# Scores of the windowed attention: two row tiles of TensorE at once, or all 128 rows one after the other

**Trace summary.** One profiled execution on the slowest core, in us unless ns is written; L12 is line 12 of the kernel. 1 busy time (PEld: TensorE's weight loads), 2 busy tenths in 40 slices (PEclk: granted clock), 3 DMA queues, 4 the chain that ended last, 5 costly groups with the idle time before them and its releaser, 6 DMA issues.

```text
span 312.6 us, 6661 instructions; the slowest of 8 cores (311.7 to 312.6 us)
## 1 busy us (share of the span) xinstructions
PE 295.0 (94%) x2474; PEld 235.4 (75%) x2474; DVE 205.5 (66%) x625; ACT 175.5 (56%) x384; POOL 99.8 (32%) x245
## 2 busy tenths in 40 slices
PE   6989998999989999999999998999999889999995
PEld 4889996999756544464699985999888766665695
DVE  2776578535698963763487457444999945637785
ACT  3645533335656468579964434335444698897731
POOL 4020127501400115327501032530245588364000
PEclk9799999999999999999999999999999999999999
DMA  6994000000000000000000000000000000000011
GB/s 179 292 315 150 3 0 3 0 2 1 2 0 0 0 2 2 1 2 0 2 3 0 2 0 2 0 3 1 2 0 3 1 2 0 2 2 3 0 34 36
DMA packets 2048, 8.24 MB, mean 26 GB/s; under 512 B 224, under 2 KB 992, under 8 KB 1760
## 3 DMA queue, kind: packets, MB, share of 16 engines
q1 hardware_dynamic: 2016, 7.81, 8.3%
HBM read 7.28 MB, written 0.52 MB: 25 GB/s over the span
## 4 chain that ended last, share of the span: by engine, by line
PE 66%; DVE 19%; ACT 8%; issue 4%; POOL 3%; DVEq 0%; ACTq 0%; POOLq 0%
PE psum L566 7%; PE psum L569 7%; PE psum L567 6%; PE psum L669 6%; PE psum L680 6%; DVE big_r L1598 5%; PE psum L786 4%; PE psum L915 3%; PE psum L554 3%; PE psum L750 3%; PE psum L923 3%; PE psum L770 3%; PE psum L898 3%; PE psum L546 2%; PE psum L839 2%
## 5 line engine op out<-in xcount | busy, mean ns | idle before, releaser
L1598 DVE TENSOR_REDUCE big_r<-psum 128x4 fp32r<-128x1024 f32 x32 | 37.5, 1220 | 11.8 <-PE psum L757 11.6
L566 PE MATMUL psum<-big_r,rW_halves 128*128 128x256 f32 x128 | 37.1, 290 | 0.8 <-DVE rW_halves L1438 0.8
L1231 POOL TENSOR_TENSOR rstd<-var_eps,minus_half 128x2 f32<-128x2 f32 (+1 forms) x24 | 18.0, 752 | 56.2 <-DVE var_eps L1381 55.9
L569 PE MATMUL psum<-big_r,rW_halves 128*128 128x256 f32 x128 | 35.8, 279 | 0.0
L567 PE MATMUL psum<-big_r,rW_halves 128*128 128x256 f32 x128 | 35.8, 279 | 0.0
L1088 ACT ACTIVATE hid<-psum 128x1024 f32<-128x1024 f32 x24 | 24.3, 1043 | 3.4 <-PE psum L770 3.1
L566 PEld LDWEIGHTS psum<-big_r,rW_halves 128*128 128x128 f32 x128 | 24.0, 188 | 2.7 <-issue 1.6
L567 PEld LDWEIGHTS psum<-big_r,rW_halves 128*128 128x128 f32 x128 | 24.1, 188 | 0.0
L750 PE MATMUL psum<-kT_r,qT_r 128*128 128x512 f32 x64 | 22.9, 440 | 1.2 <-ACT kT_r L1152 0.6
L569 PEld LDWEIGHTS psum<-big_r,rW_halves 128*128 128x128 f32 x128 | 24.0, 188 | 0.0
L1042 ACT ACTIVATE hid<-psum,w_small 128x160 f32<-128x160 f32 x32 | 10.0, 395 | 21.5 <-PE psum L669 21.5
(11 more groups left out here) (214 smaller groups left out, 789.1 us busy)
## 6 DMA issues: line engine op xcount, KB each, us to landing
w_expert<-w_expert_dram SPq DMA_DIRECT2D x2, 2048.0 KB, 18.1
kT<-w_router_dram SPq DMA_DIRECT2D x2, 512.0 KB, 7.1
qT<-w_quantised_dram SPq DMA_DIRECT2D x1, 576.0 KB, 22.7
w_dense<-w_dense_dram SPq DMA_DIRECT2D x1, 544.0 KB, 22.0
out_dram<-x SPq DMA_DIRECT2D x4, 128.0 KB, 2.4
x<-x_dram SPq DMA_DIRECT2D x1, 384.0 KB, 5.3
kT<-w_router_dram SPq DMA_DIRECT2D x1, 256.0 KB, 4.2
x<-x_dram SPq DMA_DIRECT2D x1, 128.0 KB, 2.8
```

The lines of the kernel that those rows point to most:

```text
L566: pe.matmul(o, weights[0], high, start=start, stop=False)
L569: return pe.matmul(o, weights[0], low, start=False, stop=stop)
L1231: pool.tensor_tensor(rstd[s][:, 0:rows, :], var_eps[s][:, 0:rows, :], minus_half[:, 0:rows, :], ALU.pow) \
L1598: dve.tensor_reduce(qs[s][:, t, 4 * m:4 * m + 4, USED:USED + 1], cols("row_max", s, n, 0, 0, 2 * PSF).rearrange("p (g k) -> p g k", g=KV), ...
```

**Starting point.**

- time, median of three: 315.81 us
- time of the profiled execution: 314.41 us
- its span, slowest core: 312.6 us
- spans of the eight cores: 311.7 to 312.6 us
- TensorE matmuls busy: 295.0 us (94%)
- TensorE weight loads busy: 235.4 us (75%)
- VectorE busy: 205.5 us (66%)
- ScalarE busy: 175.5 us (56%)
- GpSimd busy: 99.8 us (32%)
- granted TensorE clock, mean: 0.994 or more
- the score matmuls, line 770: 64, from 100.2 to 152.8 us, median 497 ns

**Task.**

```python
HEAD_DIM, HQ, HKV, G, WIN = 8, 16, 4, 4, 128        # x is (32, 256, 128)
Q = (x @ Wq.T).reshape(B, S, HKV, G, HEAD_DIM)
K = (x @ Wk.T).reshape(B, S, HKV, HEAD_DIM)
V = (x @ Wv.T).reshape(B, S, HKV, HEAD_DIM)
# key positions s-128 .. s+128 that lie within the sequence
scores = jnp.einsum('bskgd,bswkd->bskgw', Q, K_win) * scale
scores = jnp.where(valid[None, :, None, None, :], scores, -jnp.inf)
attn = jax.nn.softmax(scores, axis=-1)
out = jnp.einsum('bskgw,bswkd->bskgd', attn, V_win)
return out.reshape(B, S, HQ * HEAD_DIM) @ Wo.T
```

**Change tried.** Both matmuls of a unit now read all 128 rows of `kT` and `qT` in place of the 25 rows of one band. The rows of the other heads are zeros in `kT`. Columns, outputs, waits and the orders of all engines are unchanged.

```diff
                     for gi in range(2):
                         g = 2 * gp + gi
-                        rows = slice(g * PART, g * PART + USED + 1)
                         last = pe.matmul(cols("window", s, n, 0, gi * PSF, (gi + 1) * PSF),
-                                         kT[s][rows, g, k * P:(k + 1) * P], qT[s][rows, 2 * jp:2 * jp + 2, :],
+                                         kT[s][:, g, k * P:(k + 1) * P], qT[s][:, 2 * jp:2 * jp + 2, :],
                                          start=True, stop=True, skip_group_check=True)
                     last.then_inc(full("window", s, n, 0), 1)
```

**After the run.** The kernel now needs 2.2% more time.

The changed kernel takes 323.21 us, median of nine timed runs (321.30 to 324.40), beside 315.84 us for the kernel before: the ratio is 1.0218, 95% interval 1.0193 to 1.0243. Ratios leave out the few executions, of either kernel, in which the cores of one die ran at a much lower clock and the time was 339 us or more. The prediction was 318.7 us with a range to 320.3; the direction was right, the size was not.

A forecast was written before the change was run, and what follows sets the result against it. The tensor engine was taken to bound the changed stretch, except 139 to 146 us, carried by the scalar engine. Group terms of about 3.2 us, less 0.3 us absorbed, gave 315.8 + 2.9 = 318.7 us, range 316.7 to 320.3.

The forecast's parts named there:

- the near balance of the lone units: About sixteen single score pairs: +0.04 us each between full and tiled work, -0.15 us between full blocks, together near 0.
- ScalarE's stretch: Score groups at 139 to 146 us, where the scalar engine carries the chain: two groups add perhaps 0.4 of their 0.9 us.
- The four groups before 139 us: Groups of four score matmuls on the tensor path before 139 us: +0.47 (behind full work), +0.28, +0.66 and +0.66 us.
- The two groups after 146 us: Groups of four score matmuls after 146 us, where the chain is on the tensor engine again: +0.53 and +0.25 us.
- the 0.3 us that were to vanish before the end: Idle tensor time before the kernel's end was to absorb a little of the added time, say 0.3 us.
- the predicted 2.95: Net added time over the whole kernel: about 3.2 us of group terms less 0.3 us, given as 2.9 us.
- one way to a faster kernel: Waits absorb delays; row-tile switches saved beside full work, -0.15 us each, count for six to ten: near 315.0 us; faster 0.05.

**Why the prediction was right in its direction and too small.**

**The main cause.** The changed kernel takes 323.2 us for 315.8 because score matmuls that used to run at the same time now run one after another. Where two neighbouring units, four matmuls on four different row tiles, held TensorE for 0.43 us, four matmuls over all rows hold it for 1.13 us. There are eight groups of such neighbours (five took 0.43 to 0.47 us, three took 0.56 to 1.01 us, as the second unit started later) and a ninth whose units share tiles. Together they add 4.74 of the 5.01 us by which the attention stage grew, with TensorE busy for 12.00 of 12 us in its last part. With the row tiles given back to the 16 neighbouring units alone, the stage was only 1.0 us longer than before; with full rows in those 16 alone it was 4.2 us longer. The rest of the 7.4 us, about 2.4, is lost clock late in the kernel, told below. That four full matmuls would cost 1.09 us behind tiled work was predicted (measured 1.12 to 1.13), and so was the near balance of the lone units.

**Rows on tiles.** The prediction read the 0.43 us of a tiled pair as 0.43 us of streaming. Running the tiled groups' matmuls twice made 0.68 us of 0.43, so one more round costs 0.25 us, and the rest is probably the change to the next tiling. It also read 0.81 us as the price of two units that share row tiles; the second of these units waited for VectorE. The sums used measured starts of whole groups, so these errors cost them little: the widening of that group was put at 0.28 us and measured 0.31. The Trainium skill, "TensorEngine Tiling (Array Packing)", section "Key Properties", states that a change of tiling mode drains TensorE and that tiles run independently; the trace agrees, with 0.66 against 0.47 us for the same pair behind column-tiled and behind full work, and 0.43 us for two matmuls as for four.

**The step that failed most in the stage.** The prediction let ScalarE's stretch absorb the delay: between 139 and 146 us, where the chain that ended last ran over ScalarE, "perhaps 0.4" of 0.9 us were to come through, from two groups. The trace has three groups there. They added 0.66, 0.69 and 0.12 us, 1.47 in all; the one left out is probably that at 140.34 us, counted as lone units. So of the 1.07 us that this term was too small, 0.66 is the missed group and 0.41 is delay that was to be absorbed and was not. ScalarE was busy 10.00 of 10 us, but TensorE 9.79: both were nearly full, and the chain showed only one of them. From the lone unit before these groups (139.34 us) to the group behind them (146.69 us) took 7.35 us, and after the change 9.06: 1.71 us came through.

**The smaller terms.** The four groups before 139 us were put at 2.07 us and added 2.40, mostly the first: it had been waiting for VectorE, so its change of tiling was hidden before and nothing was saved in exchange (0.69 for 0.47 us). The two groups after 146 us were put at 0.78 us and added 0.87. The lone units were put at 0 and left 0.27 us, and the 0.3 us that were to vanish before the end did not. These gaps, 1.07, 0.33, 0.09 and 0.57 us, lead from the predicted 2.95 to the measured 5.01 us. With the stage alone the kernel would have taken about 320.9 us, already above the range.

**The term that was missing: the clock.** The largest single error is a term that the prediction did not have. A further 2.4 us came from granted clocks of 1.2 GHz on some cores some 100 us after the changed stage, which the time takes up because it is that of the slowest core. In a second profile of the changed kernel seven of eight cores had such a fall between 240 and 275 us, and took 160.7 to 161.9 us from the end of the attention stage to the end of the kernel, where the core without one took 159.5. Five dummy matmuls in two idle stretches there removed all of them in the profile and brought 323.90 down to 321.54 us in the same rounds. The Trainium skill, "TensorE: Matmul & The Clock Gate", section "What's actually happening", says of this clock that activity is what releases it; the dummy matmuls fit that. But the kernel before, with the same idle stretches, lost its clock there on one core of sixteen, and a kernel with all row tiles kept and only 1.2 to 1.4 us more in the stage lost it on five of eight. Neither full-row work nor a delay of 5 us is needed; what distinguishes the kernel before was not found.

**The other side.** The prediction named one way to a faster kernel: changes of tiling saved beside full work. The saving exists but is small: a lone unit behind full work saves 0.18 us at its entry (0.14 for 0.32 us from the start of the mask matmuls ahead of it) and pays 0.22 us behind (0.65 for 0.43 us).

**What to carry to other kernels.**

A row-tiled matmul must be costed with its neighbours in the engine's order: here two units on four different tiles cost as much as one, so widening them to all rows cost 0.57 to 0.70 us for six of eight such pairs of units (less for two whose second unit had been waiting) and almost nothing for a lone one. That the chain runs over another engine does not mean that it absorbs a delay: here the delayed engine was itself busy 9.79 of 10 us, and the delay came through. A busy share can hide waits, though (a group that held TensorE for 1.01 us where others took 0.43 grew by only 0.12), so compare starts with starts. On several cores read those whose clock was not disturbed for the mechanism and the slowest for the time: small idle stretches of TensorE late in a kernel cost 2.4 us here once the schedule had changed, and filling them with dummy matmuls is cheap to try.

**What the runs showed of the hardware.**

- Two and four row-tiled matmuls of 512 columns took the same 0.43 us, and eight, each tile used twice, took 0.68 us. A full-row pair took 0.47 us behind full work and 0.66 us behind column-tiled work.
- Between 240 and 275 us the clock fell from 2.4 to 1.2 GHz near idle stretches of 0.82 and 0.55 us, in a TensorE that was mostly busy (4.18 of 5 us on one such core), on 20 of 40 core profiles of the changed kernel and its three variants without dummy matmuls, on 0 of 8 with them and on 1 of 16 of the kernel before. In the second profile of the changed kernel such a fall cost its core 1.2 to 2.4 us.
- Two builds of the same program, timed in the same rounds, differed by 0.26% (0.08 to 0.44%).
